# Time mixing: plain fp32 products and no GpSimd in place of split products

### What does this kernel compute?

```python
xa = _ln(x, ln1_g, ln1_b)
xx = _shift(xa)
xk = xa * time_mix_k + xx * (1 - time_mix_k)   # xv and xr alike
k = jnp.einsum('btc,oc->bto', xk, att_Wk)      # v from xv, r from xr alike
# per channel along time, carry (aa, bb, pp) from (0, 0, -1e38); w = -exp(time_decay)
ww = time_first + kk
p = jnp.maximum(pp, ww)
e1 = jnp.exp(pp - p)
e2 = jnp.exp(ww - p)
out = (e1 * aa + e2 * vv) / (e1 * bb + e2)
ww2 = pp + w
p2 = jnp.maximum(ww2, kk)
e1b = jnp.exp(ww2 - p2)
e2b = jnp.exp(kk - p2)
carry = (e1b * aa + e2b * vv, e1b * bb + e2b, p2)
# out along time is the result of _wkv
rwkv = jax.nn.sigmoid(r) * _wkv(time_decay, time_first, k, v)
x = x + jnp.einsum('bto,co->btc', rwkv, att_Wo)
```

### What was edited?

The columns and weights stay in plain fp32 and each product is one matmul. ScalarE normalises the rows. The scans of both sequences are one scan over 2 x 257 steps, with a first step that resets the state. Of the exponents one difference, "gap", replaces two: keep is exp(-relu(gap)), add is exp(-relu(-gap)); the two mix weights come from "lead" in the same way, all clamps on ScalarE. Values are read from PSUM. GpSimd has no work. Quotients of a block are formed behind the next block's gaps, its output products follow on TensorE, and x1 is updated two blocks later. Where only new lines are shown below, the lines that they replace stand in the kernel above.

```diff
-        x_hi = sb("xa_hi", [P, KT, 2 * BI, XS], F32R)
-        x_lo = sb("xa_lo", [P, KT, 2 * BI, XS], F32R)
-        wm_hi = sb("wm_hi", [P, KT, 2, KV, D], F32R)
-        wm_lo = sb("wm_lo", [P, KT, 2, KV, D], F32R)
-        wo_hi = sb("wo_hi", [P, KT, D], F32R)
-        wo_lo = sb("wo_lo", [P, KT, D], F32R)
+        x_ring = sb("xa", [P, KT, 2 * BI, XS])
+        w_f = sb("wm_f", [P, KT, 2, KV, D])
+        w_o = sb("wo", [P, KT, D])
...
-                dve.tensor_copy(wm_hi[:].rearrange("p k m v d -> p (k m v d)"), w_f[:].rearrange("p k m v d -> p (k m v d)")).then_inc(s_pd, 1)
-                dve.tensor_copy(wo_hi[:], wo_raw[:]).then_inc(s_pd, 1)
-                dve.wait_ge(s_pd, n + 2)
-                dve.tensor_tensor(wm_lo[:].rearrange("p k m v d -> p (k m v d)"), w_f[:].rearrange("p k m v d -> p (k m v d)"),
-                                  wm_hi[:].bitcast(F32).rearrange("p k m v d -> p (k m v d)"), ALU.subtract).then_inc(s_pd, 1)
-                dve.tensor_tensor(wo_lo[:], wo_raw[:], wo_hi[:].bitcast(F32), ALU.subtract).then_inc(s_pd, 1)
...
+                for m in range(KT):
+                    dve.tensor_copy(steps[:, m], decay[:, m:m + 1].unsqueeze(2).to_broadcast([P, BI, S + 1])).then_inc(s_pd, 1)
+                dve.wait_ge(s_pd, n + KT)
+                dve.memset(steps[:, :, :, 0:1], NO_STATE).then_inc(s_pd, 1)
...
                 def projections(i, ns, first=False):
+                    pe.wait_ge(s_xa, KT * (i + 1))
                     for n in ns:
                         v, m = n // KT, n % KT
 
+                        if v == 2:
+                            pe.wait_ge(s_key, KT * i + m + 1)
                         elif not first:
+                            pe.wait_ge((s_gt, s_val)[v], KT * (i - 1) + m + 1)
                         for k in range(KT):
                             for shifted in range(2):
+                                mm = pe.matmul(p_j[n % 4][:, :], w_f[:, k, shifted, v, m * P:(m + 1) * P], ring_block(x_ring, k, i, 1 - shifted),
+                                               start=(k == 0 and shifted == 0), stop=(k == KT - 1 and shifted == 1))
+                        mm.then_inc(s_pj, 1)
 
                 def outputs(i, first=False):
+                    pe.wait_ge(s_rw, KT * (i + 1))
                     if not first:
                         pe.wait_ge(s_xu, BT * i)
                     for t in range(BT):
+                        for k in range(KT):
+                            mm = pe.matmul(p_y[:, t], rw[:, k, t * P:(t + 1) * P], w_o[:, k], start=(k == 0), stop=(k == KT - 1))
+                        mm.then_inc(s_y, 1)
+
+                def body(i, first=False, second=False, ahead=2):
                     projections(i, (4, 5))
                     if ahead >= 2:
                         transposes(i + 2)
                     if ahead >= 1:
+                        projections(i + 1, (0, 1))
+                    if not first:
+                        outputs(i - 1, second)
+                    if ahead >= 1:
+                        projections(i + 1, (2, 3))
 
...
+                def rows(i, first=False):
+                    if not first:
+                        act.wait_ge(s_tr, KT * i)
+                    for t in range(BT):
+                        tile = ds(BT * i + t, 1)
+                        act.activation(xn[:, t:t + 1], chip.h[:, tile], ACT.Identity, bias=offset[:, 1, tile], scale=rstd[:, 1, tile]).then_inc(s_xn, 1)
+
+                def columns(i):
                     if not isinstance(i, int) or i > 1:
                         act.wait_ge(s_pj, 6 * (i - 1))
                     for kt in range(KT):
                         act.wait_ge(s_tr, KT * i + kt + 1)
+                        act.activation(ring_block(x_ring, kt, i), by_image(p_t[kt][:, :]), ACT.Identity, bias=vecs[:, kt, 4:5],
+                                       scale=vecs[:, kt, 3:4]).then_inc(s_xa, 1)
 
...
+                def exponentials(i):
                     for m in range(KT):
+                        k = KT * i + m + 1
+                        act.wait_ge(s_gap, k)
+                        act.activation(part[m][:, KEEP], gap[m][:, :], ACT.Relu).then_inc(s_cl, 1)
+                        act.activation(part[m][:, ADD], gap[m][:, :], ACT.Relu, scale=-1.0).then_inc(s_cl, 1)
+                        act.wait_ge(s_ld, k)
+                        act.activation(mix[m][:, 0], lead[m][:, :], ACT.Relu).then_inc(s_cm, 1)
+                        act.activation(mix[m][:, 1], lead[m][:, :], ACT.Relu, scale=-1.0).then_inc(s_cm, 1)
+                        act.wait_ge(s_cl, 2 * k)
+                        act.activation(ka[m][:, :, :, 1:], part[m][:].rearrange("p v (b s) -> p v b s", b=BI), ACT.Exp, scale=-1.0).then_inc(s_ka, 1)
+                        act.wait_ge(s_cm, 2 * k)
+                        act.activation(mix[m][:], mix[m][:], ACT.Exp, scale=-1.0).then_inc(s_me, 1)
...
+                def body(i, first=False, ahead=2):
+                    exponentials(i)
                     if ahead >= 2:
                         rows(i + 2)
+                    gates(i, first)
+                    residual(i)
+                    if ahead >= 2:
+                        columns(i + 2)
                     if ahead >= 1:
                         keys(i + 1)
+                    reciprocals(i, first)
...
-            @block.gpsimd
-            def _(pool):
...
+                def gaps(i):
                     for m in range(KT):
+                        dve.wait_ge(s_key, KT * i + m + 1)
+                        dve.tensor_tensor_scan(flat(top[m][:]), flat(steps[:, m]), flat(key[m][:]), initial=NO_STATE, op0=ALU.add, op1=ALU.max).then_inc(s_top, 1)
+                        dve.wait_ge(s_top, KT * i + m + 1)
+                        dve.scalar_tensor_tensor(out=by_image(gap[m][:, :]), in0=key[m][:, :, 1:], scalar=decay[:, m:m + 1], in1=top[m][:, :, 0:S],
+                                                 op0=ALU.subtract, op1=ALU.subtract).then_inc(s_gap, 1)
+                        dve.scalar_tensor_tensor(out=by_image(lead[m][:, :]), in0=key[m][:, :, 1:], scalar=vecs[:, m, 6:7], in1=top[m][:, :, 0:S],
+                                                 op0=ALU.add, op1=ALU.subtract).then_inc(s_ld, 1)
+
+                def states(i):
                     for m in range(KT):
+                        k = KT * i + m + 1
+                        dve.wait_ge(s_ka, k)
+                        dve.wait_ge(s_pj, 6 * i + KT + m + 1)
+                        dve.tensor_tensor(addv[m][:, :, 1:], ka[m][:, ADD, :, 1:], by_image(p_j[KT + m][:, :]), ALU.mult).then_inc(s_av, 1)
+                        dve.tensor_tensor_scan(flat(state[m][:, DEN]), flat(ka[m][:, KEEP]), flat(ka[m][:, ADD]),
+                                               initial=0.0, op0=ALU.mult, op1=ALU.add).then_inc(s_sc, 1)
+                        dve.wait_ge(s_me, k)
+                        dve.tensor_tensor(val[m][:, :], mix[m][:, 1], p_j[KT + m][:, :], ALU.mult).then_inc(s_val, 1)
+                        dve.wait_ge(s_av, k)
+                        dve.tensor_tensor_scan(flat(state[m][:, NUM]), flat(ka[m][:, KEEP]), flat(addv[m][:]),
+                                               initial=0.0, op0=ALU.mult, op1=ALU.add).then_inc(s_sc, 1)
+
+                def ratios(i):
                     for m in range(KT):
+                        k = KT * i + m + 1
+                        dve.wait_ge(s_me, k)
+                        dve.wait_ge(s_sc, 2 * k)
+                        for q in (DEN, NUM):
+                            dve.tensor_tensor(by_image(past[m][:, q]), by_image(mix[m][:, 0]), state[m][:, q, :, 0:S], ALU.mult).then_inc(s_pa2, 1)
+                        dve.wait_ge(s_pa2, 2 * k - 1)
+                        dve.tensor_tensor(den[m][:, :], past[m][:, DEN], mix[m][:, 1], ALU.add).then_inc(s_dn, 1)
                     for m in range(KT):
+                        k = KT * i + m + 1
+                        dve.wait_ge(s_val, k)
+                        dve.wait_ge(s_pa2, 2 * k)
+                        dve.tensor_tensor(num[m][:, :], past[m][:, NUM], val[m][:, :], ALU.add).then_inc(s_nm, 1)
                     for m in range(KT):
+                        k = KT * i + m + 1
+                        dve.wait_ge(s_nm, k)
+                        dve.wait_ge(s_gt, k)
+                        dve.tensor_tensor(num[m][:, :], num[m][:, :], gate[m][:, :], ALU.mult).then_inc(s_q, 1)
+
+                def quotients(i, first=False):
+                    for m in range(KT):
+                        k = KT * i + m
+                        dve.wait_ge(s_y0, k + 1)
+                        dve.wait_ge(s_dn, k + 1)
+                        dve.tensor_tensor(den[m][:, :], den[m][:, :], rec[m][:, :], ALU.mult).then_inc(s_nw, 1)
+                    for m in range(KT):
+                        k = KT * i + m
+                        dve.wait_ge(s_nw, 2 * KT * i + m + 1)
```

(205 more changed lines are left out.)

43 lines of the change are left out of this document (12 added, 31 removed).

### Where does the old version spend its time?

The page is one execution under the profiler, slowest core; times in us unless marked ns, Lnnn a source line. Parts: engine busy times, 40 slices in busy tenths (PEclk is TensorE's granted clock), DMA queues, the critical chain, the costliest instruction groups (busy, mean ns, idle before and its releaser), DMA issues. The chain is left out here.

```text
span 2339.5 us, 29966 instructions
## 1 busy us (share of the span) xinstructions
PE 1688.8 (72%) x8740; PEld 1430.4 (61%) x8740; DVE 1810.2 (77%) x3233; ACT 1054.1 (45%) x1673; POOL 738.3 (32%) x535
## 2 busy tenths in 40 slices
PE   0056674618999699999999999446657189993876
PEld 0045553617888588888888888335546178783665
DVE  8938999545776588888888888479999567776887
ACT  0027664313333355555555555235555455542554
POOL 0304444006400223333333333224344133331554
PEclk9986776558999799999999999668778599996999
DMA  4220000210200444444455444400000100001001
GB/s 128 109 83 1 0 0 0 76 39 10 29 18 18 149 113 123 129 124 122 125 130 130 128 124 95 98 11 0 0 0 0 41 1 0 0 0 37 19 18 37
DMA packets 88125, 132.48 MB, mean 57 GB/s; under 512 B 26225, under 2 KB 67697, under 8 KB 86913
## 3 DMA queue, kind: packets, MB, share of 16 engines
q1 hardware_dynamic: 68352, 107.57, 14.9%
q0 software_dynamic: 19712, 24.20, 5.9%
HBM read 101.78 MB, written 30.04 MB: 56 GB/s over the span
## 5 line engine op out<-in xcount | busy, mean ns | idle before, releaser
L100 PE MATMUL p_r<-xs_hi,w_hi_r 128*128 128x512 f32 x736 | 295.6, 402 | 28.2 <-DVE g_r L1181 25.2
L102 PE MATMUL p_r<-xs_hi,w_lo_r 128*128 128x512 f32 x736 | 291.8, 396 | 0.0
L101 PE MATMUL p_r<-xs_lo,w_hi_r 128*128 128x512 f32 x736 | 291.4, 396 | 0.0
L1397 POOL DMA_INDIRECT h_acc<-y_out,slot_token x92 | 145.1, 1577 | 436.4 <-ACT y_out L1462 415.4
L100 PEld LDWEIGHTS p_r<-xs_hi,w_hi_r 128*128 128x128 f32 x736 | 139.5, 189 | 61.4 <-DVE g_r L1181 28.0
L1389 POOL DMA_INDIRECT x_in<-token_rows,slot_token x92 | 114.2, 1241 | 180.1 <-POOLq L1204 150.1
L102 PEld LDWEIGHTS p_r<-xs_hi,w_lo_r 128*128 128x128 f32 x736 | 139.2, 189 | 32.5
L101 PEld LDWEIGHTS p_r<-xs_lo,w_hi_r 128*128 128x128 f32 x736 | 139.6, 190 | 28.7
L1157 ACT ACTIVATE lin_r<-p_r,b 128x512 f32<-128x512 f32 x184 | 124.4, 676 | 46.4 <-PE p_r L102 41.6
L1166 ACT ACTIVATE sg_r<-g_r 128x512 f32<-128x512 f32 x92 | 58.2, 633 | 182.5 <-DVE g_r L1183 182.5
L100 PE MATMUL p_s<-x_hi,w_hi_s 128*128 (+1 forms) x256 | 103.0, 402 | 42.3 <-PEq L1216 42.3
(11 more groups left out here) (407 smaller groups left out, 5643.0 us busy)
## 6 DMA issues: line engine op xcount, KB each, us to landing
w_raw<-in_w SPq DMA_DIRECT2D x115, 512.0 KB, 3.6
h<-in_x SPq DMA_DIRECT2D x4, 1024.0 KB, 8.0
h_rows<-h SPq DMA_DIRECT2D x4, 1024.0 KB, 3.9
h<-h_rows SPq DMA_DIRECT2D x4, 1024.0 KB, 5.3
token_rows<-xn_rows SPq DMA_DIRECT2D x8, 512.0 KB, 3.0
h_acc<-h SPq DMA_DIRECT2D x8, 512.0 KB, 2.9
h<-h_acc SPq DMA_DIRECT2D x8, 512.0 KB, 8.8
out_h<-h SPq DMA_DIRECT2D x8, 512.0 KB, 2.9
```

What stands on the lines that cost most here:

```text
L100: pe.matmul(out, w_hi, m_hi, start=(first and k == 0), stop=False)
L101: pe.matmul(out, w_hi, m_lo, start=False, stop=False)
L102: mm = pe.matmul(out, w_lo, m_hi, start=False, stop=(last and k == n - 1))
L1397: pool.indirect_dma_start(scratch["h_acc"], bass.IndirectOffsetOnAxis(ap=route.token[:, BT * n + t, 0:1], axis=0), y_out[:, n % 2, t], Non ...
```

### How fast was the old version?

| | before |
|---|---|
| median of 3 runs | 2341.29 us (2341.26 to 2343.06) |
| profiled execution's own time | 2341.36 us |
| its span in the trace | 2339.5 us |
| VectorE (DVE) busy | 1810.2 us, 77% |
| TensorE (PE) busy | 1688.8 us, 72% |
| ScalarE (ACT) busy | 1054.1 us, 45% |
| GpSimd (POOL) busy | 738.3 us, 32% |

### What did the forecast say?

VectorE was taken to bound the time mixing. Seven periods falling from 36 to 29 us give 49, removed weight splits about 5, first projection and drain cost about 6: in all 48 us, so 2293 us, range 2275 to 2318.

### What happened to the run time?

New time over old: 0.9676, so faster.

The changed kernel takes 2265.57 us, median of 4 runs (2262.76 to 2268.87), against 2341.28 (2341.04 to 2343.06): a ratio of 0.9676, 95% interval 0.9658 to 0.9693. The profiled execution took 2262.76 us, its span 2260.9.

A forecast was written before the change was run, and what follows sets the result against it.

The forecast's parts named there:

- the slow instruction: VectorE's second-half "keep" in time mixing, 1.68 us beside a GpSimd subtract; such instructions should fall to about 0.69.
- the block of 29 us: Time mixing: one block of 512 tokens falls from 36 to 29 us; seven such periods gain 49 us.
- TensorE and VectorE at 27 us each: Work per time-mixing block: TensorE 24 x 0.88 + 8 x 0.46 + 2, VectorE summed by instruction; each about 27 us.
- added two because the engines would not mesh: Time-mixing block: three engines within 3 us of each other will not mesh perfectly, so 29 us is expected.
- The eight transposes: TensorE, each block: eight fp32 transposes of 128 columns take 1.97 us, entered as 2 us.
- The 24 projections: TensorE, each block: 24 fp32 products at 0.88 us each.
- the output products: TensorE, each block: 8 products at 0.46 us each; two blocks late, they have time enough.
- The 512-column fp32 product: TensorE: one plain fp32 product of 512 columns should cost 0.86 to 0.98 us; 0.88 was used.
- the delay: Time mixing: output products run two blocks late, have time enough and add no wait.
- the preparation: In front of the blocks: the removed weight splits, the largest 3.36 us, give about 5 us.
- Start and drain: Before and behind the blocks: a slower first projection in fp32 and the longer drain cost about 6 us.
- The risk named for the other side: TensorE at half clock needs 54 us, bounds the block, kernel about 2470 us; held unlikely, chance of slower 0.06.

### Why was the prediction right in its direction and wrong in its size?

The main cause of the gain is that GpSimd no longer slows VectorE. With GpSimd's work cut to single columns in the old kernel, the block's instructions on the other engines kept, a block of 512 tokens fell from 36.2 to 27.45 us and the kernel from 2342.2 to 2283.7. With ten GpSimd subtracts per block, whose results nothing uses, put into the new kernel the block rose from 24.9 to 30.7 us and the kernel to 2301.8. The prediction named this and priced the slow instruction nearly rightly (1.68 us, expected 0.69 with GpSimd idle, measured 0.77 with its work cut). Plain fp32 products alone, in the old kernel, give 2301.7 us; that is in part the same gain, since they take four of ten GpSimd instructions per block away.

The forecast was a gain of 48 us, to 2293; measured were 75.7 (78.6 between the spans of the two traces). The step that failed is the block of 29 us: it takes 24.93 us, and the seven blocks gained 73.6 us in the traces where 49 were forecast. The prediction had put TensorE and VectorE at 27 us each and added two because the engines would not mesh; all three parts were too high:

- TensorE takes 24.9 us, and that is the block. The eight transposes, put at 2 us, take 0.88 from their start to that of the next product: the row of the old kernel that gave 1.97 us came from a stretch where the granted clock was 0.50, behind 12 us without work. The 24 projections were put at 0.5 us too much, the output products at 0.2.
- The 512-column fp32 product, put at 0.88 us, takes 0.86, but that is luck. The lower of its two bounds, 0.86, was given without a row, and the upper one, 0.98, was four transposes of 128 columns at the clock of 0.50. At full clock a transpose takes 0.11 us and four take 0.44; the product leaves two records where a transpose leaves one, and takes twice as long. The two errors cancelled. The Trainium skill, page "FP8 and Floating Point Precision", section "TensorE Precision Notes", gives true fp32 four passes; 0.86 us against 0.234, the start-to-start time of one split product in a version whose gate uses three of them, is 3.7 times, near it.
- VectorE was put at 27 us, near the sum of recorded durations. Its records overlap: two of 0.69 us start 0.6 apart, and in a block it is busy 24.5 us.
- The engines do mesh, but only with the delay of the quotients and their output products by one block: with it undone VectorE waits 4.7 us a block for ScalarE, a block takes 30.1 us and the kernel 2294.9. The prediction said of the delay only that it adds no wait; it is worth 5.2 us a block, and 29 us the kernel.

Of the other terms the preparation holds: it gains 5.1 us where 5 were forecast. Start and drain were to cost 6 us and together cost 0.5. The risk named for the other side, TensorE at its lower clock level, did not come: in the steady blocks, where TensorE has no pause, the clock is 1.00. It shows once, in an early block, where waits of 1.85 and 0.91 us are followed by a clock of 0.66 over 5 us and the block takes 26.1 us.

VectorE's 24.5 us and a loop of waits of 24.83 lie close behind TensorE's 24.93. With four VectorE instructions per block left out (the Newton step), the block stays at 24.93 us. With four of TensorE's gate products left out as well, blocks take 24.83 and 26.4 us in turn. The loop holds them at 24.83: key projections, logarithm and exponential, exponentials, row pass, gates and the next key projections one after another. In every second block a lower granted clock (0.93 over 25 us) adds 1.6 us. Only with the logarithms moved beside the second key projection did the block fall, to 23.0 us, and the kernel to 2247.8; that version lacks half of the gate's products. With the gate whole, by split products, and still without the Newton step the kernel took 2255.7 us.

How the remaining 2.5 us per block between GpSimd's part and the whole divide among joint scans, the single gap and the clamps moved to ScalarE was not tried one by one.

### What carries over to other kernels?

Where VectorE bounds a stage, compare the same instruction and shape with GpSimd busy and idle beside it: here the difference was 8.8 us of a block of 36.2. Price a block by start-to-start times at the clock that it will have, not by summed durations or by a row behind an idle stretch. When cutting one full engine does nothing, cut two at once, and if that does nothing, look for the loop of waits.

### What was not expected of the hardware?

With some TensorE work removed, waits of 1.86 and 1.00 us, which came in each block, were followed by a granted clock of 0.66 over 5 us in every second block: the same eight products took 8.83 us in place of 7.13, and 1.7 us of the 3.4 taken off were given back in those blocks. In the blocks between, the same waits were followed by a clock of 1.00; why only every second block is hit, these runs do not show. In the steady blocks of the changed kernel, where TensorE has no pause, the clock was 1.00 throughout.
